# Normalise, route, rank and scatter per 1024 tokens in the two expert layers

## What was changed

Both layer norm stages ahead of the expert layers are dropped, and the expert layer takes over the norm in four blocks of 1024 tokens (`LEADS`, eight tiles each). For a block, TensorE turns the raw tiles, VectorE takes the mean and centres, ScalarE squares, VectorE sums the squares and takes the inverse root by three Newton steps from an integer seed; the logits come from router weights whose mean has been taken off and are scaled afterwards. Picking, ranking (with the counts of the earlier blocks carried in `before`) and the scatter then follow for the block. In the first layer blocks 0 and 1 run ahead of the shared expert's items, blocks 2 and 3 are placed among items 1 to 4; the shared items read their input by turning the normalised rows. In the second layer the four blocks run one after another, and x is loaded in four parts. The high parts of the first two tile weights are now cast after all scatters and no longer between the first and the second half.

```diff
+                if x_from is not None:
+                    for c in range(LEADS):
+                        cs = slice(c * LT * P, (c + 1) * LT * P)
+                        sp.dma_start(x[:, cs], x_from[:, cs]).then_inc(x_in[c], 16)
+                sp.dma_start(ident[:, :], consts["identity"]).then_inc(loaded, 16)
...
                 def turn_in(q):
                     n = q - FIRST
-                    if n == 0:
-                        pe.wait_ge(slots_ready, 2)
-                    pe.wait_ge(slot_in[n % ROWS_RING], (n // ROWS_RING + 1) * 16)
-                    if n:
+                    if q:
                         pe.wait_ge(x_low, q)
+                    if is_tile(q):
+                        pe.wait_ge(slot_in[n % ROWS_RING], (n // ROWS_RING + 1) * 16)
+                    else:
+                        pe.wait_ge(normed, q * 4 // LT + 1)
                     for k in range(4):
-                        last = nc.tensor.transpose(in_ps[:, k * P:(k + 1) * P], slot_rows[:, n % ROWS_RING, k, 0:P],
-                                                   idwr[:, 0:P])
+                        src = slot_rows[:, n % ROWS_RING, k, 0:P] if is_tile(q) else rows[:, 0, q * 4 + k, 0:P]
...
+                def lead(c):
+                    if x_from is not None:
+                        pe.wait_ge(x_in[c], 16)
+                    if c:
+                        pe.wait_ge(slots_ready, 2 * c)
+                    for h, to in enumerate((back_ps, small_ps)):
+                        for k in range(4):
+                            t = c * LT + h * 4 + k
+                            last = nc.tensor.transpose(to[:, k * P:(k + 1) * P], x[:, t * P:(t + 1) * P], ident[:, :])
+                        last.then_inc(turn_mm, 1)
+                    pe.wait_ge(centred, 2 * c + 1)
+                    pe.wait_ge(wr_ready, 1)
+                    for k in range(LT):
+                        t = c * LT + k
+                        last = nc.tensor.matmul(back_ps[:, k * E:(k + 1) * E], x[:, t * P:(t + 1) * P], wr_mid[:, :],
+                                                start=True, stop=True)
...
+                def rank_of(c):
+                    pe.wait_ge(centred, 2 * c + 2)
+                    pe.wait_ge(chosen_ready, c + 1)
+                    ranks = small_ps[:, 0:LT * E].rearrange("p (t e) -> p t e", e=E)
+                    last = nc.tensor.matmul(ranks, below[:, :], chosen[:, :, :], start=True, stop=False)
+                    if c:
+                        nc.tensor.matmul(ranks, ones[:, :], before[:, :].rearrange("p (o e) -> p o e", o=1).broadcast_to(
+                            [P, LT, E]), start=False, stop=False)
+                    for back in range(1, LT):
+                        last = nc.tensor.matmul(ranks[:, back:LT, :], ones[:, :], chosen[:, 0:LT - back, :],
+                                                start=False, stop=back == LT - 1)
+                    last.then_inc(rank_mm, 1)
...
                     if q >= 2:
-                        pe.wait_ge(y_taken, q - 1)
+                        pe.wait_ge(y_taken, q - 1 if is_tile(q) else q)
+                    elif q == 1 and not is_tile(q):
+                        pe.wait_ge(y_taken, 1)
                     for b in range(B):
                         pe.wait_ge(low_ready, q * B + b + 1)
                         for k, (wi, m) in enumerate(PASSES):
-                            last = nc.tensor.matmul(y_ps[:, q % 2, :], w[0:widths[b], wi, UPW + b * P:UPW + (b + 1) * P],
+                            last = nc.tensor.matmul(y_bank(q), w[0:widths[b], wi, UPW + b * P:UPW + (b + 1) * P],
                                                     hid_part[m][0:widths[b], q % 2, b, :],
                                                     start=b == 0 and k == 0, stop=b == B - 1 and k == 2)
                     last.then_inc(y_mm, 1)
...
+
+                lead(0)
+                rank_of(0)
+                lead(1)
+                rank_of(1)
+                if shared:
+                    turn_in(0)
+                    item(0)
+                    item(1)
+                    lead(2)
+                    item(2)
+                    rank_of(2)
+                    item(3)
+                    lead(3)
+                    item(4)
+                    rank_of(3)
+                    count()
+                    item(5)
+                    item(6)
+                else:
+                    for c in (2, 3):
+                        lead(c)
+                        rank_of(c)
+                    count()
+                    turn_in(0)
+                for q in range(FIRST - 1 if shared else 0, ITEMS):
+                    item(q)
                 expert_down(ITEMS - 1)
...
+                def lead(c):
+                    act.wait_ge(centred, 2 * c + 2)
+                    nc.scalar.activation(square_of[:, :, :], rows[:, 0, c * LT:(c + 1) * LT, 0:P],
+                                         ACT.Square).then_inc(squared, 1)
+                    act.wait_ge(shifted, c + 1)
+                    nc.scalar.activation(prob[:, :, :], prob[:, :, :], ACT.Exp).then_inc(powers, 1)
+                    act.wait_ge(normed, c + 1)
+                    nc.scalar.copy(rows[:, 1, c * LT:(c + 1) * LT, 0:P],
+                                   rows[:, 0, c * LT:(c + 1) * LT, 0:P]).then_inc(rows_copied, 1)
+
+                lead(0)
+                lead(1)
+                if not shared:
+                    lead(2)
+                    lead(3)
...
+                    if shared and q in (1, 3):
+                        lead(2 + q // 2)
...
-                for k in range(2):
-                    if k:
-                        take_w_high(0)
-                        take_w_high(1)
-                    pool.wait_ge(slots_ready, k + 1)
-                    for t in range(TILES):
-                        nc.gpsimd.indirect_dma_start(
-                            xs_dram, bass.IndirectOffsetOnAxis(slot_of[:, k, t:t + 1], 0),
-                            rows[:, k, t, 0:SLOT_ROW], None).then_inc(scattered, 16)
+                for c in range(LEADS):
+                    pool.wait_ge(rows_copied, c + 1)
+                    pool.wait_ge(marked, 4 * (c + 1))
+                    for k in range(2):
+                        pool.wait_ge(slots_ready, 2 * c + k + 1)
+                        for t in range(c * LT, (c + 1) * LT):
+                            nc.gpsimd.indirect_dma_start(
+                                xs_dram, bass.IndirectOffsetOnAxis(slot_of[:, k, t:t + 1], 0),
+                                rows[:, k, t, :], None).then_inc(scattered, 16)
+                take_w_high(0)
+                take_w_high(1)
...
+                def lead_pick(c):
+                    mine = rows[:, 0, c * LT:(c + 1) * LT, 0:P]
+                    for h, src in enumerate((back_ps, small_ps)):
+                        turned = src[:, :].rearrange("p (k d) -> p k d", d=P)
+                        half = slice(h * 4, h * 4 + 4)
+                        dve.wait_ge(turn_mm, 2 * c + h + 1)
+                        done(nc.vector.tensor_reduce(mean[:, half], turned, AX.X, ALU.add))
+                        done(nc.vector.tensor_scalar(mean[:, half], mean[:, half], 1.0 / P, None, ALU.mult))
+                        nc.vector.tensor_tensor(
+                            mine[:, half, :], turned, mean[:, half].rearrange("p (t o) -> p t o", o=1).broadcast_to([P, 4, P]),
+                            ALU.subtract).then_inc(centred, 1)
+                    dve.wait_ge(squared, c + 1)
+                    done(nc.vector.tensor_reduce(var[:, :], square_of[:, :, :], AX.X, ALU.add))
+                    done(nc.vector.tensor_scalar(var[:, :], var[:, :], 1.0 / P, EPS, ALU.mult, ALU.add))
+                    done(nc.vector.tensor_scalar(rstd[:, :].bitcast(I32), var[:, :].bitcast(I32), -0.5, RSQRT_SEED, ALU.mult, ALU.add))
+                    done(nc.vector.tensor_scalar(var[:, :], var[:, :], -0.5, None, ALU.mult))
+                    for _ in range(3):
+                        done(nc.vector.tensor_tensor(guess[:, :], rstd[:, :], rstd[:, :], ALU.mult))
+                        done(nc.vector.tensor_tensor(guess[:, :], guess[:, :], var[:, :], ALU.mult))
+                        done(nc.vector.scalar_tensor_tensor(out=rstd[:, :], in0=guess[:, :], scalar=1.5, in1=rstd[:, :],
+                                                            op0=ALU.add, op1=ALU.mult))
+                    dve.wait_ge(logit_mm, c + 1)
+                    done(nc.vector.tensor_tensor(prob[:, :, :], back_ps[:, 0:LT * E].rearrange("p (t e) -> p t e", e=E),
+                                                 wide(rstd), ALU.mult))
+                    done(nc.vector.tensor_reduce(top[:, :], prob[:, :, :], AX.X, ALU.max))
+                    nc.vector.tensor_tensor(prob[:, :, :], prob[:, :, :], wide(top), ALU.subtract).then_inc(shifted, 1)
+                    nc.vector.tensor_tensor(mine, mine, wide(rstd, P), ALU.mult).then_inc(normed, 1)
```

(148 more changed lines are left out.)

90 lines of the change are left out of this document (15 added, 75 removed).

## What the kernel has to compute

```python
def _layernorm(x, axis=-1, eps=1e-05):
    return (x - mean(x)) / sqrt(var(x) + eps)
def _L0_ffn_ref(x, ...):              # D, F, E, K = 128, 512, 8, 2
    shared = gelu(x @ W1s + b1s) @ W2s + b2s
    topw, topi = top_k(softmax(x @ Wr), 2); topw = topw / sum(topw)
    h = gelu(einsum('bsd,edf->bsef', x, W1p) + b1p)
    priv = einsum('bsef,efd->bsed', h, W2p) + b2p
    return shared + sum over the two chosen experts of topw * priv
def _L1_ffn_ref(x, ...):              # C, E, H, K = 128, 8, 341, 2
    topk_probs = topk_probs / (sum(topk_probs) + 1e-9)
    h = silu(flat @ w1) * (flat @ w3);  y = h @ w2
    return sum over the two chosen experts of topk_probs * y
x = x + _L0_gnn_ref(_layernorm(x), ...)
x = x + _L0_ffn_ref(_layernorm(x), ...)
x = x + _L1_gnn_ref(_layernorm(x), ...)
x = x + _L1_ffn_ref(_layernorm(x), ...)
```

## Where the time went without the edit

| what | value |
|---|---|
| time, median of 3 runs | 2210.76 us (2210.24 to 2213.16) |
| the profiled execution's own time, and its span | 2216.81 us, 2215.0 us |
| TensorE matmul busy | 1808.7 us (82%) |
| VectorE busy | 1462.1 us (66%) |
| ScalarE busy | 1197.0 us (54%) |
| GpSimd busy | 523.7 us (24%) |
| mean granted TensorE clock | 0.891 |

### One profiled run, no edit

The page is one execution under the profiler, slowest core; times in us unless marked ns, Lnnn a source line. Parts: engine busy times, 40 slices in busy tenths (PEclk is TensorE's granted clock), DMA queues, the critical chain, the costliest instruction groups (busy, mean ns, idle before and its releaser), DMA issues. The chain is left out here.

```text
span 2215.0 us, 22031 instructions
## 1 busy us (share of the span) xinstructions
PE 1808.7 (82%) x7765; PEld 1017.9 (46%) x7765; DVE 1462.1 (66%) x1732; ACT 1197.0 (54%) x1353; POOL 523.7 (24%) x437
## 2 busy tenths in 40 slices
PE   6899996574996661899999999999999946109995
PEld 2444442353775240455555555555555522106774
DVE  2788884454994336777789778977898733207882
ACT  2344442263772135877777777777777711105551
POOL 0000000174885011000013002300130020465883
PEclk7999998697998665899999999999999976559997
DMA  2799990463553123400221022102210002824444
GB/s 91 228 304 305 306 304 22 64 97 98 159 154 108 78 79 133 133 14 22 84 65 56 28 75 75 56 27 72 67 56 27 27 24 61 98 66 135 140 124 136
DMA packets 175477, 232.34 MB, mean 105 GB/s; under 512 B 33029, under 2 KB 138757, under 8 KB 166277
## 3 DMA queue, kind: packets, MB, share of 16 engines
q1 hardware_dynamic: 165382, 210.31, 32.7%
q0 software_dynamic: 9984, 20.60, 3.1%
HBM read 168.72 MB, written 62.14 MB: 104 GB/s over the span
## 5 line engine op out<-in xcount | busy, mean ns | idle before, releaser
L1497 ACT ACTIVATE rows_masks<-rows_u,attn_big_gap 128x1024 fp8e4<-128x1024 f32 x640 | 681.6, 1139 | 141.8 <-PE rows_sel_ps L1377 135.9
L1377 PE MATMUL rows_sel_ps<-rows_masks,attn_vz 128*102 128x512 fp8e4 x2048 | 483.3, 381 | 30.5 <-DVE rows_masks L1556 30.5
L1377 PEld LDWEIGHTS rows_sel_ps<-rows_masks,attn_vz 128*102 128x102 bf16 x2048 | 253.8, 126 | 260.6 <-issue 77.6
L1556 DVE TENSOR_TENSOR rows_masks<-rows_masks,rows_edges 128x1024 int32<-128x1024 int32 x256 | 327.4, 1279 | 17.1 <-ACT rows_masks L1497 17.1
L1541 DVE TENSOR_SCALAR rows_masks<-rows_u,attn_gap 128x1024 fp8e4<-128x1024 f32 x384 | 297.2, 802 | 13.4 <-PE rows_sel_ps L1377 10.5
L1383 PE MATMUL rows_pair_ps<-rows_edges,attn_vz 128*102 128x512 fp8e4 x1024 | 257.6, 379 | 0.0
L275 PE MATMUL graph_feat_ps<-graph_sim,graph_g 128*128 128x512 f32 x512 | 232.8, 598 | 5.0 <-ACT graph_sim L305 5.0
L825 POOL DMA_INDIRECT results<-ffn_y_rows,ffn_slot_rows x184 | 194.5, 1057 | 58.5 <-issue 47.8
L305 ACT ACTIVATE graph_sim<-graph_sim 128x2048 f32<-128x2048 f32 x64 | 122.4, 1913 | 158.8 <-DVE graph_sim L343 158.8
L1390 PE MATMUL rows_hole_ps<-rows_holes,attn_feats 128*128 128x512 fp8e4 x768 | 197.1, 379 | 0.0
L343 DVE SCALAR_TENSOR_TENSOR graph_sim<-graph_adj 128x2048 f32<-128x2048 f32 x64 | 146.6, 2290 | 49.2 <-PE graph_feat_ps L275 49.2
(11 more groups left out here) (198 smaller groups left out, 2312.3 us busy)
## 6 DMA issues: line engine op xcount, KB each, us to landing
graph_adj<-adj SPq DMA_DIRECT2D x64, 1024.0 KB, 7.9
edge_bytes<-graph_edges SPq DMA_DIRECT2D x64, 256.0 KB, 8.3
rows_u<-u_rows SPq DMA_DIRECT2D x32, 512.0 KB, 5.1
rows_edges<-edge_bytes SPq DMA_DIRECT2D x32, 512.0 KB, 3.6
ffn_raw<-pack SPq DMA_DIRECT2D x24, 512.0 KB, 3.5
ffn_raw<-pack SPq DMA_DIRECT2D x23, 533.0 KB, 3.7
ffn_slot_rows<-slots SPq DMA_DIRECT2D x46, 260.0 KB, 3.6
ffn_rows<-results SPq DMA_DIRECT2D x32, 256.0 KB, 5.2
```

What stands on the lines that cost most here:

```text
L1377: return nc.tensor.matmul(sel_ps[0:2 * PART, 2 * i + half, :], vz[:, j, h // 2, at:at + 2 * PART], masks[:, slot, j % 2, i, half * W:(half ...
L1497: last = nc.scalar.activation(masks[:, entry % RING, j, i, :], u[:, n % 2 * 2 + i, :], ACT.Sigmoid, bias=big_gap[:, 2 * e + j, h:h + 1], s ...
L1556: nc.vector.tensor_tensor(mine, mine, here.broadcast_to([P, 2, 2, CH // 4]), ALU.bitwise_and).then_inc(masks_ready, 1)
```

## Forecast, written ahead of the run

The prediction took the serial token scatter on GpSimd, 64 transfers per layer waiting for all 4096 tokens, to hold up the tile experts. Sum: 2210.8 - 45 (second layer) - 10 (first layer) = 2156 us, range 2142 to 2176.

## Measured

Faster: a run takes 2.6% less time than it did.

The changed kernel took 2154.14 us (median of 4 runs, 2153.54 to 2156.47) against 2210.77 us before: a ratio of 0.9744, 95% interval 0.9727 to 0.9761, so 56.6 us less. Run again later, beside other kernels, it gave 0.9723 (0.9706 to 0.9739). The profiled execution took 2153.74 us, with a span of 2151.9 us. The two profiled executions lie 63.1 us apart (2216.81 and 2153.74), more than the medians, so stretches read from the two traces can add up to more than 56.6 us.

A forecast was written before the change was run, and what follows sets the result against it.

The forecast's parts named there:

- Sixteen scatters take about as long as a block, so blocks after the first hide behind GpSimd: Both expert layers: a block of 1024 tokens costs 20 us, sixteen scatters about the same, so later blocks are hidden.
- the scatter would start near 1859: Second layer: the scatter waits for a quarter of the tokens and starts near 1859 instead of 1904.23.
- The scatter ends 45 us earlier in the second layer: Second layer: starting near 1859, the scatter ends 45 us earlier; the sum takes all 45 us as gain.
- a little: Second layer: padding and weight loads, which wait for the last count, may eat a little of the 45 us; no size.
- the two suspects: Second layer: the padding loads and the weight loads, both waiting for the last count; no size given.
- I take 10 us as the gain in the first layer: First layer: 40 us of normalisation go, but blocks between shared items delay the last slots; 10 us taken as gain.
- the last places in the table near 481: First layer: two leading blocks of 20 us, five items of about 7 us and two blocks put the last slots there.
- the scatter's end near 501: First layer: the scatter ends near 501, after last slots near 481; before, its last transfer was at 518.08.
- The stop that the forecast named for this: First layer: first two tile weights, now cast behind the scatter, hold up VectorE's seventh and eighth item; no size.

## Afterwards

### Why the prediction was right, and where a size was off

**The cause.** The kernel became 56.6 us faster because the token scatter, 64 indirect transfers on GpSimd and 82 us in each expert layer, no longer waits for all 4096 tokens. It starts when 1024 are ranked, and the rest of the normalising and routing runs under it. With that overlap taken away (GpSimd held until all four blocks of 1024 tokens had their places in the table) the same kernel took 2249.56 us in two runs, against 2213.89 us for the kernel before beside it. So normalising in four blocks without a stage of its own gave nothing by itself: in the second layer it brought the first scatter 82.3 us after the load of x, where norm stage and routing took 73.3 us. Whether a fused norm over all tokens in one pass would have gained is not shown.

**"Sixteen scatters take about as long as a block, so blocks after the first hide behind GpSimd": right.** In the second layer a block took 18.4 to 18.5 us and sixteen scatters about 21 us, so the places of the second, third and fourth block were there 2.9, 5.4 and 7.9 us before GpSimd came to them, and it has no gap over the usual 0.30 or 0.31 us between its transfers from 1836.99 to 1918.95. That the scatter would start near 1859 in the clock of the kernel before was met to 0.1 us (28.2 us after the load of x), by two small errors that cancel: TensorE's first work on x came 5 us later than before and not 3, and the first block took 18.1 us and not 20.

**"The scatter ends 45 us earlier in the second layer": right for the scatter, too much for the layer.** From the load of x to the last scatter it took 110.1 us in place of 155.9, which is 45.8 us less. To the first tile matmul 40.3 us are left, and 38.3 us of time (34.5 to 41.8) when only the second layer was changed. The forecast allowed for "a little" lost to padding and weight loads, and gave it no number; it was 5.5 us. The padding is queued when the last count is known, so it now runs under the last scatters, whose landing takes 7.78 us and not 2.32. Writing each padding region in one transfer brought the landing back to 2.43 us and the kernel from 2152.93 to 2148.06 us. Loading the weights ahead of the padding brought nothing (2159.31 us), and the tiles then waited for the last of the padding, 10.45 us from its issue: of the two suspects that the forecast named together, it was the padding, by the way it was written (packet size and number of transfers changed together in that run).

**"I take 10 us as the gain in the first layer": the term that was mis-sized.** It was 18.8 us to the first tile matmul, and 18.3 us of time if the 38.3 us of the second layer are taken from the whole. The forecast added two leading blocks, five shared items and two more blocks one after another, put the last places in the table near 481 (the parts that it names make 476) and the scatter's end near 501, 17 us earlier than before, and kept 10 of these 17. The last places were there at 470.3, and the last scatter started at 490.1 in place of 518.1, 28.0 us earlier. The two leading blocks took 18 to 19 us each in place of 20, and the mixed stretch from the second block's places at 404.9 to the fourth's took 65.4 us and not 75 (five items of 7 us and two blocks of 20): items and blocks overlap on different engines, with TensorE busy for 47.1 us and VectorE for 47.6 us of it.

Behind the last scatter the forecast's 17 and 10 leave 7 us for a loss; it was 9.7 us, as the first tile matmul came 18.4 us after the last scatter and before it came 8.7 us after. The stop that the forecast named for this, VectorE held up at the cast of the first weights, came: 13.47 us, from 490.4 to 503.9. But it alone did not keep the tiles: with the weights loaded ahead of the padding it was 1.69 us, and the first tile matmul came no sooner after the layer's start (149.7 us against 147.1), because the tile's rows came no sooner.

**The sum.** 45 and 10 make 55; 38 and 18 were measured. That the total fits to 2 us is luck: one term was 7 too large and the other some 8 too small. The direction and the mechanism were no luck.

**The placement between the items** is no part of the gain. With all four blocks ahead of the shared items (the expert work that needs no table) the first layer's tiles started 5.7 us sooner after the layer's start, since the scatter ran without its gaps of 15.2 and 6.45 us and its tail, with padding and weights, lay under the shared items; that kernel took 0.9709 of the time before, against 0.9744 and 0.9723 in two measurements of the changed kernel, and by time alone the difference isn't settled.

### What to carry to other kernels

Where a long serial transfer waits for a step over all the data, cut that step so that a part takes about as long as its share of the transfer; the parts may even cost more than the whole did, as here. Then look at what waits for the last part only (here counts, table, padding, weights): it used to have the whole transfer to hide under, and now stands at its end. Work that fills a wait looks better kept for the end of the transfer, where the last wait is, than spread through the part that feeds it: here that was 5.7 us in the trace, and not settled by time.

### What the runs showed of the hardware

- An indirect transfer of 128 rows mostly costs GpSimd 0.96 us and 0.30 us of issue, whether VectorE is all but idle (second layer before the change, busy for 3.4 of 78 us) or busy with a block (after it, 14.4 of 18.4 us). The blocks' work on VectorE didn't slow the scatter.
- VectorE operations over 8, 64 and 256 columns took 0.17, 0.22 and 0.42 us in these traces, so a quarter of the tokens costs a good half of the time in each small step. This is one reason why four blocks in a row are slower than one pass; how much of it is not shown. The page "VectorE: DVE Perf Modes" of the Trainium skill, section "The TRN2 errata — SBUF-src ops pay a fixed extra latency per instruction", names such a fixed part in each instruction; the traces agree.
- A transfer's landing depends on what else is queued: 512 KB of weights took 9.9 us from issue to use in the first layer of the changed kernel, behind the padding, against a median of 3.8 us for that load.
